# Cross attention: the log shift ahead of the weighted products, and the log's remainder between two remainder halves

## The diff under test

GpSimd takes the first remainder half of a unit, then the log remainder of the next unit, then the second half. On TensorE the log shift comes ahead of both quarters of the weighted products. In it both products with `xlog_hi` come first and wait only for that; then those with `xlog_lo` wait for the remainder.

```diff
-            for w in range(UNITS + 1):
-                if w < UNITS:
-                    pool.wait_ge(x_log, 2 * w + 2)
-                    if w >= 2:
-                        pool.wait_ge(x_shift2, w - 1)
-                    pool.tensor_tensor(xlog_lo[:, w % 2, :], xlog[:, w % 2, :], xlog_hi[:, w % 2, :],
-                                       ALU.subtract).then_inc(x_lo, 1)
-                if w == 0:
-                    continue
-                a, hi, lo, cols = weights_of(w - 1)
-                pool.wait_ge(x_exp2, w)
-                for heads in (slice(0, 8), slice(8, 16)):
-                    pool.tensor_tensor(lo[:, heads, cols], a[:, heads, cols], hi[:, heads, cols],
-                                       ALU.subtract).then_inc(x_low, 1)
+            def low_half(w, half):
+                if not 0 <= w < UNITS:
+                    return
+                a, hi, lo, cols = weights_of(w)
+                heads = slice(8 * half, 8 * half + 8)
+                pool.wait_ge(x_exp2, w + 1)
+                pool.tensor_tensor(lo[:, heads, cols], a[:, heads, cols], hi[:, heads, cols],
+                                   ALU.subtract).then_inc(x_low, 1)
+
+            def split_log(w):
+                if not 0 <= w < UNITS:
+                    return
+                pool.wait_ge(x_log, 2 * w + 2)
+                if w >= 2:
+                    pool.wait_ge(x_shift2, w - 1)
+                pool.tensor_tensor(xlog_lo[:, w % 2, :], xlog[:, w % 2, :], xlog_hi[:, w % 2, :],
+                                   ALU.subtract).then_inc(x_lo, 1)
+
+            for w in range(UNITS + 2):
+                low_half(w - 2, 0)
+                split_log(w - 1)
+                low_half(w - 2, 1)
...
                 pe.wait_ge(x_exp, w + 1)
-                pe.wait_ge(x_lo, w + 1)
-                for half in range(2):
-                    o = slot_of(w)[:, half, :].rearrange("p (h q) -> p h q", q=64)
-                    for part in (xlog_hi, xlog_lo):
+                for part, ready, count in ((xlog_hi, x_log, 2 * w + 1), (xlog_lo, x_lo, w + 1)):
+                    pe.wait_ge(ready, count)
+                    for half in range(2):
+                        o = slot_of(w)[:, half, :].rearrange("p (h q) -> p h q", q=64)
                         last = mm(o, minus_ident16[:, :], part[:, w % 2, :].unsqueeze(1).broadcast_to([128, 8, 64]),
                                   False, part is xlog_lo)
...
             for w in range(UNITS + 4):
                 energies(w)
+                shift_log(w - 2)
                 weighted(w, 0)
-                shift_log(w - 2)
                 weighted(w, 1)
```

## The computation

```python
# x (4, 512, 128): self attention, cross attention over 154 context rows, mixture FFN
energy = jnp.einsum('bhqd,bhkd->bhqk', Qh, Kh) * scale      # 16 heads of 8
attn = jax.nn.softmax(energy, axis=1)                       # over the heads, not the keys
out = jnp.einsum('bhqk,bhkd->bhqd', attn, Vh)
```

## The kernel as it stood

| what | value |
|---|---|
| median of three runs | 688.14 us (686.88 to 689.22) |
| the profiled execution, its span | 687.01 us, 685.2 us |
| TensorE busy | 593.9 us, 87% |
| VectorE, ScalarE, GpSimd busy | 447.2, 370.4, 368.7 us |
| TensorE busy in 540 to 560 us | 17.26 of 20 us |
| GpSimd busy in 540 to 560 us | 12.61 of 20 us |

### One profiled run, no edit

How to read it: one execution, slowest core, us unless ns; L and a number is a source line. 1 busy time by engine, 2 the same in 40 slices (tenths; PEclk the granted TensorE clock), 3 DMA queues, 4 the chain that set the end, 5 groups by cost and what they waited for, 6 DMA issues and landing times.

```text
span 685.2 us, 17242 instructions
## 1 busy us (share of the span) xinstructions
PE 593.9 (87%) x7236; PEld 334.7 (49%) x7236; DVE 447.2 (65%) x701; ACT 370.4 (54%) x570; POOL 368.7 (54%) x295
## 2 busy tenths in 40 slices
PE   4779999999999999999999999686879888754795
PEld 1235556566656666565665543233445555521231
DVE  2637777587877878787787155777666677474432
ACT  2636666565556655566655414367557676524540
POOL 1587788587676676766767800057565566600000
PEclk9989999999999999999999999889899999955599
DMA  8522322323233232332323000000000000000001
GB/s 256 131 47 48 79 64 57 84 49 94 57 86 81 62 91 56 89 74 67 91 51 94 1 1 0 2 3 2 1 3 1 2 2 3 2 0 0 1 15 46
DMA packets 33311, 32.43 MB, mean 47 GB/s; under 512 B 5361, under 2 KB 31186, under 8 KB 33234
## 3 DMA queue, kind: packets, MB, share of 16 engines
q1 hardware_dynamic: 33234, 31.33, 18.5%
HBM read 5.04 MB, written 1.05 MB: 9 GB/s over the span
## 4 chain that ended last, share of the span: by engine, by line
PE 55%; POOL 15%; DVE 14%; issue 10%; ACT 3%; DMA 1%; POOLq 0%; SPq 0%; DVEq 0%; ACTq 0%
PE ps L1062 52%; POOL r L433 7%; DVE m_q L810 6%; POOL xn_lo L433 5%; PE ps L1215 2%; POOL xlog_lo L426 2%; DVE xe L765 1%; DVE parts L765 1%; POOL r L396 1%; POOL k_stack L363 1%; DVE r L1020 1%; DMA biases<-in_bias_qkv 1%; DVE r L852 1%; ACT r L713 0%; PE ps L1169 0%
## 5 line engine op out<-in xcount | busy, mean ns | idle before, releaser
L396 POOL TENSOR_TENSOR r<-r 128x1024 f16<-128x1024 f32 x128 | 239.7, 1895 | 92.0 <-ACT r L534 92.0
L810 DVE TENSOR_REDUCE m_q<-ps 128x2 f32<-128x1024 f32 x128 | 156.3, 1221 | 68.6 <-PE ps L1062 68.6
L1062 PE MATMUL ps<-r 96*128 96x64 f16 (+3 forms) x1536 | 158.1, 261 | 9.3 <-ACT r L640 4.7
L534 ACT ACTIVATE r<-ps 128x1024 f32<-128x1024 f32 x128 | 126.3, 1011 | 51.5 <-PE ps L1062 51.3
L1062 PEld LDWEIGHTS ps<-r 96*128 96x128 f16 (+3 forms) x1536 | 71.3, 100 | 78.9 <-ACT r L640 12.9
L1062 PE MATMUL ps<-v_hi,r 128*128 128x65 f16 x2048 | 105.1, 194 | 4.5 <-POOL r L396 4.5
L1062 PEld LDWEIGHTS ps<-v_hi,r 128*128 128x128 bf16 (+1 forms) x2048 | 99.0, 98 | 12.2 <-issue 6.8
L1062 PE MATMUL ps<-v_lo,r 128*128 128x64 f16 x1024 | 100.9, 193 | 0.0
L1062 PEld LDWEIGHTS ps<-v_lo,r 128*128 128x128 bf16 x1024 | 94.2, 99 | 0.2
L881 DVE TENSOR_REDUCE xm<-ps 128x64 bf16<-128x1024 f32 x40 | 49.0, 1225 | 46.7 <-PE ps L1062 46.3
L426 POOL TENSOR_TENSOR xlog_lo<-xlog,xlog_hi 128x64 f16<-128x64 f32 x40 | 12.3, 307 | 110.8 <-ACT xlog L630 110.8
(11 more groups left out here) (192 smaller groups left out, 1006.9 us busy)
## 6 DMA issues: line engine op xcount, KB each, us to landing
r<-parts SPq DMA_DIRECT2D x96, 128.0 KB, 2.5
r<-xe SPq DMA_DIRECT2D x96, 128.0 KB, 2.5
xT<-in_x SPq DMA_DIRECT2D x4, 256.0 KB, 6.1
r<-m_row SPq DMA_DIRECT2D x64, 1.0 KB
out_T<-xT SPq DMA_DIRECT2D x4, 256.0 KB
r<-in_wo SPq DMA_DIRECT2D x1, 512.0 KB, 7.8
r<-in_wq SPq DMA_DIRECT2D x1, 384.0 KB, 4.2
r<-in_wk SPq DMA_DIRECT2D x1, 384.0 KB, 4.6
```

What stands on the lines that cost most here:

```text
L396: pool.tensor_tensor(prob_lo[:, h, tiles, :], prob[:, h, tiles, :], prob_hi[:, h, tiles, :], ALU.subtract).then_inc(lo_pool, 1)
L534: act.activation(prob[:, h, 2 * half:2 * half + 2, :], st[half], ACT.Exp, scale=DH ** -0.5).then_inc(exp_done[half], 1)
L810: dve.tensor_reduce(m_q[:, slot, :, q], ps[:, 5:7, :], AX_X, ALU.max).then_inc(max_done, 1)
L1062: return pe.matmul(o, lhsT, rhs, start=start, stop=stop, skip_group_check=True)
```

## Measured

The kernel now needs 2.6% less time.

| kernel | median | ratio to before, 95% interval |
|---|---|---|
| before | 687.51 us (686.88 to 689.22) | |
| with the change | 669.03 us (667.77 to 669.37) | 0.9743 (0.9719 to 0.9768) |

A forecast was written before the change was run, and what follows sets the result against it. In cross-attention no engine was taken as full; TensorE stopped once per tile of two units. Saving 0.7 to 0.8 us for each of 14 to 16 tiles, about 11 us, gave 677 us, between 671 and 683.

The forecast's parts named there:

- this mechanism: Cross-attention, TensorE: log-shift products stand behind weighted products that wait 1.24 us for the first remainder half, delaying the second exponential.
- a loop of about 3.15 us per unit: Cross-attention after the change: exponential 1.02, half 1.02, remainder 0.31, two products about 0.6, handovers about 0.2 us.
- the length of the old tile: Cross-attention before the change: a pair of units, 4.43 us even and 3.05 us odd, takes 7.48 us.
- The new tile: Cross-attention after the change: a pair falls to 6.3 us by the loop alone, but is held at about 6.7.
- TensorE's other work: Cross-attention: transposes, projection and norm products squeezed in on TensorE hold a pair of units at about 6.7 us.
- the first half now fills GpSimd's idle time ahead of the logarithm: Cross-attention, GpSimd: the first remainder half needs only the exponential, so it runs before the logarithm; no separate size given.
- The danger named: Cross-attention: later log remainder lengthens every unit's loop by some 0.1 us or more, about 691 us; chance of slower 0.08.
- the first units without weighted products: Start of cross-attention: the first twelve units, which have no weighted products, stay as they are.
- the stages behind: After cross-attention: nothing changes there; it only begins earlier by the gain, about 11 us.

## Review

### Why the prediction was right in direction and short in size

**The main cause.** With TensorE's log shift moved ahead of the weighted products, and nothing else changed, the kernel took 668.82 us against 687.0 us; the whole change takes 669.03 us. Before, the shift stood in TensorE's queue behind products that waited for a remainder half from GpSimd, although it needed nothing of that half. In the timeline of the kernel before, the weighted products start at 544.84 us after a wait of 1.24 us, and only behind them come the four products of the shift, of which these are two:

```profile
545.25 0.38 PE L1062 MATMUL ps<-xlog_hi,minus_ident 128*128 128x512 f16 x1
...
545.47 0.38 PE L1062 MATMUL ps<-xlog_lo,minus_ident 128*128 128x512 f16 x1
```

The second exponential, which waits for the shift, came late with them in every other unit. The prediction named this mechanism, and it was right: it expected a loop of about 3.15 us per unit, and with the whole change 3.10 us was measured wherever TensorE had no other work.

**The step that failed: the length of the old tile.** The prediction counted 0.7 to 0.8 us for each tile of two units, about 11 us in all: an old tile of 7.48 us against a new one of 6.7. From second exponential number 9 to number 39, which is 15 tiles, 117.79 us were measured before and 100.42 us after. That is 7.85 and 6.69 us a tile, 1.16 us less for each, 17.37 us in all.

The new tile came out as predicted, but only as a mean, and with some luck. TensorE's other work was to hold every tile at 6.7 us; in the first five (units 10 to 19), where no transposes, projections or norms are squeezed in, nothing holds them, and they take 6.21 us. The other ten take 6.94 us.

The old tile was mis-sized: 7.48 us is one tile at full clock, and the mean was 0.37 us longer. The smaller part, 0.08 us, is there at full clock too: without the time lost to the clock, 4.36 us by the next paragraph, the mean is 7.56 us ((117.79 - 4.36) / 15), as three of the tiles hold a unit of 3.51 or 3.52 us in place of 3.02. Over 15 tiles that is 1.2 us.

The larger part is the clock, a term that the prediction put at nothing. In the kernel before the granted clock fell to 0.50, from 2.4 to 1.2 GHz, four times in these units, at 482, 488, 512 and 536 us, each time behind a stop of TensorE at the weighted products. Seven units were longer by 1.09, 0.64, 0.14, 0.44, 1.04, 0.85 and 0.16 us, together 4.36 us, than the same units in a run that had them at full clock. That run kept the order of before and only filled idle time ahead of the weighted products with extra products: it took 683.77 us, 3.2 us less, with those four falls gone and one new one later, so the clock costs time in its own right. In 25 runs of the kernel before, time and clock went together: the two slowest (690.61 and 691.39 us) had the lowest mean granted clock, 0.922, and the three fastest (684.73 to 685.06 us) the highest, 0.939 to 0.941. With the change those stops are gone, and the clock stays at 1.00 from 452 to 576 us. The kernel before had shown a granted clock of 0.83, 0.91 and 0.92 in the three stretches of 20 us from 480 to 540 us, and the prediction made no term of it.

The sum: 11.7 us by the prediction's own tiles (15 x 0.78), 1.2 for the longer ones and 4.4 for the clock are 17.3 us of the 17.37 measured. The stage was already 0.45 us ahead at unit 9, and what comes behind it took 0.2 us more, so the profiled spans differ by 17.6 us. The medians differ by 18.5 us; the last 0.9 us lies within the spread of the runs: the profiled execution before was 0.5 us below its median and the one after 0.3 us above.

**GpSimd's new order was given credit that it does not have.** The prediction wrote that the first half now fills GpSimd's idle time ahead of the logarithm. It does, but that was not on the path. With GpSimd's order changed alone, TensorE's wait for the halves fell from 13.9 to 3.9 us and the kernel took 686.79 us, the time of before, as the log shift now waited for a later remainder. And TensorE's order alone does as well as the whole.

**The danger named was real, and larger per unit than priced.** The prediction feared that the later log remainder would lengthen each unit by 0.1 us or more, to about 691 us. Its sum does not hold at 0.1 us, which over 40 units is 4 us, less than the 11 us of the tiles; 691 us takes about 0.35 us. With both orders changed but one joint wait for the remainder, most units took 3.61 us in place of 3.10, and the kernel 686.08 us: the gain is lost. In the change the separate wait undoes that, since the two products with the 16-bit logarithm run while the remainder is still being computed. So two of the three parts of the change, GpSimd's order and the separate wait, cancel each other. TensorE's order with the separate wait, and GpSimd as before, was not run; whether it would be faster still is open.

**Right were** the first units without weighted products, which were to stay as they are: from number 1 to number 9 both kernels take 24.83 us, though only in sum, as units of 2.90 and 3.2 to 3.4 us in turn became units of 3.10. They are ten (number 0 to 9) and not twelve. Right were also the stages behind, which begin earlier and take the same time, 90.2 and 90.4 us.

### What to carry to other kernels

In an engine that works in order, ask of each wait what stands behind it and does not need it; moving the work on the critical loop ahead of a wait that it does not share was worth 18 us here, by one line. Before making the blocking step come earlier, check what that delays: 10 us less of that wait was worth nothing here, as the log remainder came later. When a change has several parts, run them one by one: here one brought everything, and the other two only paid for each other. And size a loop by its mean over the stage with the granted clock beside it, not by one clean turn: here stops of TensorE cost 4.4 us by the clock on top of their own length.

### What the runs showed of the hardware

TensorE's clock fell to half without any long standstill. In the kernel before no idle time of TensorE was over 1.36 us between 452 and 595 us, and ahead of the falls at 482, 488, 512 and 536 us the rows show stops of 1.36, 1.03, 1.24 and 0.80 us at the weighted products. The first and the last of them:

```profile
480.29 0.18 PE L1062 MATMUL ps<-xv,xa 128*128 128x16 f16 x1 [1.36 <-POOL xn_lo L433]
...
536.37 0.20 PE L1062 MATMUL ps<-xv,r 128*128 128x16 f16 x2 [0.80 <-POOL r L433]
...
537.17 0.63 PE L1062 MATMUL ps<-xlog_lo,minus_ident 128*128 128x512 f16 x1
537.60 0.63 PE L1062 MATMUL ps<-xlog_hi,minus_ident 128*128 128x512 f16 x1
538.02 0.63 PE L1062 MATMUL ps<-xlog_lo,minus_ident 128*128 128x512 f16 x1
```

Like stops elsewhere, of 1.24 us at 497, 504, 544 and 575 us, were followed by no fall; why some are and others not, and why the clock of the kernel with extra products fell at 564 us, stays open. During a fall the products of 512 columns start 0.42 to 0.43 us apart, as here, and at full clock 0.21 to 0.22 us. The Trainium skill, page "TensorE: Matmul & The Clock Gate", section "What's actually happening", says that the clock has two states, 1.2 and 2.4 GHz, that the throttled one is the default, and that activity releases the throttle. The trace agrees: it grants 0.50 and 1.00, and with products added ahead of the four stops it stayed at 1.00 there.
